# The first row numbers of the expert block are loaded at the end of the routing block

## What was changed

The function that loads the records of a tile moves out of the expert block and takes its buffers as arguments. Its buffers and semaphores are made ahead of all blocks. SyncE waits for the scatters at the end of the routing block and issues there the eight loads of the first two tiles, which were the first that it issued in the expert block.

```diff
+def load_rows(eng, d, s, to, loaded):
+    n = SLOT_TILE // P
+    eng.dma_start(to[:, 0:n].rearrange("p j o -> p (j o)"),
+                  d["slots"][bass.ds(s, n * P), :].rearrange("(p j) o -> p (j o)", p=P)).then_inc(loaded, 16)
+    eng.dma_start(to[0:SLOT_TILE - n * P, n], d["slots"][bass.ds(s + n * P, SLOT_TILE - n * P), :]).then_inc(loaded, 16)
...
             for b in range(2):
                 sp.wait_ge(s_xns[b], 16 * NCH // 2)
 
+            sp.wait_ge(s_scat, 16 * TOP * TT)
+            for to, loaded in ((keep["rows_g"], keep["gather_rows_loaded"]), (keep["rows_i"], keep["scatter_rows_loaded"])):
+                for b in range(2):
+                    load_rows(sp, d, b * REGION, to[b], loaded[b])
...
             n = bound(sp)
-            first, second = (0, 0), (1, 2 * REGION)
-            for b in range(2):
-                load_rows(first, b, rows_g, s_rg)
-            for b in range(2):
-                load_rows(first, b, rows_i, s_ri)
             for b in range(2):
                 sp.wait_ge(s_xg[b], 48)
-                load_rows(second, b, rows_g, s_rg)
+                load_rows(sp, d, (2 + b) * REGION, rows_g[b], s_rg[b])
```

More of the change, by code:

```diff
@@ L1422, in experts @@
         c_d_p = sb("c_d_p", [P, 2, D], F32R)
-        rows_g = [sb(f"rows_g{b}", [P, 3, 2], I32) for b in range(2)]
-        rows_i = [sb(f"rows_i{b}", [P, 3, 2], I32) for b in range(2)]
         x_g = [sb(f"x_g{b}", [P, 3, D]) for b in range(2)]
@@ L1435, in experts @@
         yb = [gu[1]] + [pb(f"y{j}", [P, D]) for j in range(2)]
-        s_rg = [sem(f"gather_rows{b}_loaded") for b in range(2)]
-        s_ri = [sem(f"scatter_rows{b}_loaded") for b in range(2)]
+        rows_g, rows_i, s_rg, s_ri = (keep[n] for n in ("rows_g", "rows_i", "gather_rows_loaded", "scatter_rows_loaded"))
         s_wgh, s_wgl = sem("w_gu_high"), sem("w_gu_low")
@@ L1469, in pair_of @@
                 return (entry(it, 0, CHUNKS - 1), entry(it, 1, (E_N - 2) * REGION + REGION - SLOT_TILE))
[L1471 to L1478, removed]
-            n = bound(sp)
-            first, second = (0, 0), (1, 2 * REGION)
-            for b in range(2):
-                load_rows(first, b, rows_g, s_rg)
-            for b in range(2):
-                load_rows(first, b, rows_i, s_ri)
+            n = bound(sp)
             for b in range(2):
                 sp.wait_ge(s_xg[b], 48)
-                load_rows(second, b, rows_g, s_rg)
+                load_rows(sp, d, (2 + b) * REGION, rows_g[b], s_rg[b])
             sp.wait_ge(s_wgl, 1)
@@ L1498, in _ @@
                     wait_apart(sp, s_xg[b], it * 48 + 96, one)
-                    load_rows(later, b, rows_g, s_rg)
+                    load_rows(sp, d, later[1] + b * REGION, rows_g[b], s_rg[b])
                     e = after[0] * 2 + 1 if b == 0 else later[0] * 2
@@ L1511, in _ @@
                     wait_apart(sp, s_ys[b], it * 48 + 48, one)
-                    load_rows(after, b, rows_i, s_ri)
+                    load_rows(sp, d, after[1] + b * REGION, rows_i[b], s_ri[b])
             rows, lists, stored = (sp.to_reg(v) for v in (n * 32 + 64, n * 32 + 32, n * 48))
@@ L1784, in adaln_moe_kernel @@
         }
+        for n in ("gather", "scatter"):
+            keep["rows_" + ("g" if n == "gather" else "i")] = [sb(f"{n}_rows{b}", [P, 3, 2], I32) for b in range(2)]
+            keep[f"{n}_rows_loaded"] = [ctx.enter_context(nc.semaphore(f"{n}_rows{b}_loaded")) for b in range(2)]
         keep["late_loaded"] = ctx.enter_context(nc.semaphore("late_wmod_loaded"))
```

## The computation

```python
h = _layernorm(x) * (1 + ca) + sa
x = x + ga * _L0_attn_ref(h, Wqkv_w, Wqkv_b)
h = _layernorm(x) * (1 + cb) + sb
w, sel = _routing(h, gate_w)                       # top 4 of 32, weights sum to 1
cw_large = zeros((T, 32)).at[rows, sel].add(w)
cw_small = zeros((T, 16)).at[rows, sel // 2].add(w)
large = sum over e of (silu(h @ Wg[e]) * (h @ Wu[e]) * cw_large[:, e]) @ Wd[e]
small = the same with cWg, cWu, cWd and cw_small
return x + gb * (large + 0.05 * small)
```

## The kernel as it stood

| what | value |
|---|---|
| time, median of 3 runs | 1500.46 us (1500.3 to 1502.2) |
| the profiled execution: its time, its span | 1501.22 us, 1499.5 us |
| PE busy, of the span | 1375.6 us (92%) |
| DVE, ACT, POOL busy | 960.3, 649.7, 491.0 us |
| mean DMA rate over the span | 121 GB/s |
| median time from issue to landing of a scatter into `slots` | 2.1 us |
| granted TensorE clock, 920 to 944 us | 0.50 |
| granted TensorE clock, 944 to 963.3 us | 0.87 |

### Profiler output for the unedited kernel

One profiled execution on the slowest core, in us unless ns is written; L12 is line 12 of the kernel. 1 busy time (PEld: TensorE's weight loads), 2 busy tenths in 40 slices (PEclk: granted clock), 3 DMA queues, 4 the chain that ended last, 5 costly groups with the idle time before them and its releaser, 6 DMA issues. The chain is left out here.

```text
span 1499.5 us, 21924 instructions
## 1 busy us (share of the span) xinstructions
PE 1375.6 (92%) x7193; PEld 836.2 (56%) x7193; DVE 960.3 (64%) x1564; ACT 649.7 (43%) x1190; POOL 491.0 (33%) x517
## 2 busy tenths in 40 slices
PE   8899997999999999999999820999999999999995
PEld 6344453434444434444434310788888888888884
DVE  2777756666666666666668781566766766666664
ACT  2222211555555555555554301445445444455452
POOL 0222130113121111111111775344545454444544
PEclk9999985999999999999999965899999999999998
DMA  9434251823233131313002430667777777777766
GB/s 299 156 106 148 71 142 41 176 55 66 64 101 72 43 80 35 85 29 85 2 2 85 130 104 19 162 162 180 186 170 170 172 179 192 193 172 187 184 163 161
DMA packets 110783, 180.96 MB, mean 121 GB/s; under 512 B 32354, under 2 KB 59490, under 8 KB 106498
## 3 DMA queue, kind: packets, MB, share of 16 engines
q1 hardware_dynamic: 89826, 136.85, 33.4%
q0 software_dynamic: 20896, 43.34, 14.3%
HBM read 131.52 MB, written 48.09 MB: 120 GB/s over the span
## 5 line engine op out<-in xcount | busy, mean ns | idle before, releaser
L917 DVE TENSOR_REDUCE max_part<-m_bank 128x2 f32<-128x1024 f32 (+2 forms) x320 | 326.0, 1061 | 211.1 <-PE m_bank L1215 147.6
L894 ACT ACTIVATE probs<-s_bank 128x512 f32<-128x512 f32 (+3 forms) x640 | 307.4, 533 | 278.9 <-PE s_bank L1256 278.1
L1274 PE MATMUL o_bank<-probs,v_all 128*33 128x512 f32 (+3 forms) x1280 | 266.2, 537 | 0.0
L1256 PE MATMUL s_bank<-q_st,k_st 98*128 98x512 f32 (+3 forms) x640 | 229.6, 433 | 3.8 <-ACT probs L894 3.8
L1551 POOL DMA_INDIRECT out<-y_sb,rows_i x96 | 168.8, 1758 | 196.0 <-DVE y_sb L1664 172.0
L1256 PEld LDWEIGHTS s_bank<-q_st,k_st 98*128 98x128 f32 x640 | 106.0, 190 | 150.0 <-issue 78.5
L1734 PE MATMUL gu<-x_p,w_gu_p 128*128 128x320 f32 x1152 | 176.5, 311 | 2.8 <-DVE x_p L1634 2.8
L1734 PEld LDWEIGHTS gu<-x_p,w_gu_p 128*128 128x128 f32 x1152 | 173.8, 190 | 7.5 <-DVE x_p L1634 3.0
L812 POOL TENSOR_SCALAR_AFFINE_SELECT probs<-probs 128x256 f32<-128x256 f32 x128 | 52.0, 406 | 292.2 <-ACT probs L894 290.9
L1529 POOL DMA_INDIRECT x_g<-x_norm,rows_g x102 | 105.6, 1035 | 102.6 <-PE gu L1715 52.4
L1274 PEld LDWEIGHTS o_bank<-probs,v_all 128*33 128x33 f32 x1280 | 61.3, 110 | 117.9 <-issue 105.3
(11 more groups left out here) (186 smaller groups left out, 1802.2 us busy)
## 6 DMA issues: line engine op xcount, KB each, us to landing
w_gu<-in_w_gu SPq DMA_DIRECT2D x35, 768.0 KB, 6.1
q_st<-qk_parts SPq DMA_DIRECT2D x48, 256.0 KB, 7.7
k_st<-qk_parts SPq DMA_DIRECT2D x48, 256.0 KB, 7.9
w_d<-in_w_d SPq DMA_DIRECT2D x35, 256.0 KB, 6.9
w_d<-in_w_d SPq DMA_DIRECT2D x70, 128.0 KB, 8.2
c_gu<-in_w_gu_s SPq DMA_DIRECT2D x17, 512.0 KB
qk_parts<-part_hi SPq DMA_DIRECT2D x32, 256.0 KB, 2.5
qk_parts<-part_lo SPq DMA_DIRECT2D x32, 256.0 KB, 2.8
```

The source lines that it names most:

```text
L894: nc.scalar.activation(probs[:, blk % KEEP_P, q0:], s_bank[:, h, q0:], ACT.Exp, scale=DH ** -0.5).then_inc(s_exp, 1)
L917: nc.vector.tensor_reduce(max_part[:, :, i, c], m_bank[:, u % 2, :, 0:w], AX.X, ALU.max).then_inc(s_red, 1)
L1256: nc.tensor.matmul(s_bank[:, h, q0:], k_st[s][h][:, (kt + j) * P:(kt + j + 1) * P], q_st[s][h][:, c * CH + q0:(c + 1) * CH], start=True, s ...
L1274: last = nc.tensor.matmul(o_bank[64 * h:64 * h + DH + 1, c % 2, q0:], v_all[:, kt + j, 2 * st + h, :], probs[:, (4 * n + 2 * j + h) % KEEP ...
```

## On the chip

Change in run time: -0.29%.

The changed kernel takes 1497.02 us (median of 22 runs, 1490.81 to 1504.25) against 1500.87 us before (22 runs, 1497.05 to 1503.33). The ratio is 0.9971 with a 95% interval of 0.9961 to 0.9981: faster by 2.9 to 5.9 us.

What follows compares the result with a forecast made beforehand. The prediction took TensorE's chain, and the serial path ahead of its first transpose, to bound the kernel. Removing 4.1 plus about 1.1 us, or 5.2 us, gave 1495.4 us, 8 times in 10 between 1493.8 and 1498.8.

Steps and rivals of the forecast that it cites:

- TensorE is the chain to the end, so an earlier start counts one for one: Expert block from its first transpose at 937.49: TensorE never idles in the chain, so an earlier start shortens the kernel equally.
- SyncE's issues of the eight loads fit beside GpSimd's own end: End of routing block: SyncE's 4.8 us of issues end near 924.6, before the next block begins near 925.4 to 926.
- I take it: End of routing block: some 5.5 us after the last scatter's landing were inferred to be GpSimd's end after indirect transfers.
- The row numbers no longer take 4.1 us: Start of expert block: 4.1 us from SyncE's first load (926.31) to GpSimd's first gather (930.38) leave the path.
- The gathers run ahead of VectorE's splits, worth about 1.1 us: First tile of the expert block: gathers no longer run beside VectorE's weight splits, saving about 1.1 us.
- the ceiling of 1.4 us: First tile's three gathers: the most they were estimated to gain by running ahead of VectorE's weight splits, up to 1.4 us.
- Nothing else changes: Rest of the kernel: the forecast's sum held only the row-number and gather terms, with no gain elsewhere.
- The sum: Whole kernel: 4.1 us for the row numbers plus about 1.1 us for the gathers, or 5.2 us saved.

## Review

### Why the prediction was right, and where its terms were off

The main cause of the 3.9 us (1500.87 to 1497.02 us) is that the loads of the gathers' row numbers run beside GpSimd's 5.285 us DRAIN, its closing instruction at the end of the routing block, where every other engine waits anyway, instead of behind it. From the last scatter to TensorE's first transpose the kernel took 19.84 and 19.78 us in two traces before and 16.19 and 16.17 us in two after. With only the gathers' lists moved it took 16.26 us; with SyncE's transfers doubled, so that they no longer fit beside the DRAIN, 20.10 us.

- *TensorE is the chain to the end, so an earlier start counts one for one.* This held up to the last two or three tiles: TensorE has no wait between tiles in either kernel, and the 3.6 us of the start lie inside the interval of the measured gain (2.9 to 5.9 us). It did not hold for the tail. In five of the eight traces, the profiled one of the kernel before among them, the chain that ended last leaves TensorE 38 to 51 us before the end. It goes through gathers, then through a load of a small expert's down weights for a further pair (10.4 to 12.4 us), ScalarE's split behind that load and the last scatter-adds. Both kernels do this in some traces and not in others, so it blurs the gain and doesn't explain it. Two pieces of that chain in the kernel before (start us, us, what):

```profile
1471.33 12.36 DMA c_d<-in_w_d_s
1483.72 1.06 ACT c_gu_p L1572
```

- *SyncE's issues of the eight loads fit beside GpSimd's own end.* This held, with the room that the forecast gave it (0.8 us forecast, 0.7 us measured): 4.32 us of issues (917.73 to 922.05, where 4.8 us were forecast) and 0.37 us for its own end. The inference was drawn from a gap in which no engine worked; the trace of before already had the instruction itself, the DRAIN of 5285 ns from 919.9, which would have turned "I take it" into a reading.
- *The row numbers no longer take 4.1 us.* This term was too large: it is 3.3 us. I took it that GpSimd would gather as soon as the block starts. It first loads its loop bound and sets up the gather, which starts 0.84 us after ScalarE's first work, where 4.16 us stood before.
- *The gathers run ahead of VectorE's splits, worth about 1.1 us.* This term was too large by about as much, and is the one furthest off for its size: it is 0.35 us (7.11 us from first gather to first transpose before, 6.76 us after). Two of the three gathers ran free (0.99 and 0.95 us), but the third started at 927.51, just behind a split that had started at 927.18, and took 2.20 us. With the splits held back until the gathers had landed it took 0.91 us and the stretch 5.74 us, 1.37 us under the 7.11 of before; so the ceiling of 1.4 us was right. Started 0.84 us earlier, with the block, the third gather would have been issued at about 926.7, ahead of the split; this wasn't tried. The Trainium skill, on the page "SBUF — State Buffer", section "Who interferes with whom", says that a VectorE instruction with two SBUF inputs contends with a GpSimd instruction that reads SBUF, and that the second to issue is blocked until the first is through. The trace agrees for the gather: the split ends at 928.94 and the gather 0.77 us later, at 929.71, not far from the 0.91 us that it took alone. It doesn't show the other direction: VectorE's next split starts at 928.85, behind the gather's start, and takes 1.22 us beside it, as long as a split of this size takes with no gather beside it (1.22 us, where the splits were held back).
- *Nothing else changes.* A term was missing: TensorE's steady tile takes 16.747 instead of 16.786 us, 1.2 us over 30 tiles, in both traces of each kernel. It is 16.747 us again with GpSimd's wait left out, with the splits held back, and with only the gathers' lists moved. It is spread thin: no piece of the chain within a tile differs by more than about 0.01 us (60 matmuls take 8.80 and 8.79 us). I suspect the addresses of the buffers, which the new ones may shift; doubling SyncE's transfers, which adds buffers at the same place, gave 16.767 us ((1449.94 - 963.71) / 29). That addresses are the reason wasn't tried and stays open.
- *The sum.* 5.2 us were forecast, 3.85 us measured between the medians. The traces add up to 3.65 us at the start and 1.2 us in the tiles, 4.9 us, which is inside the interval too. The over-sized terms (1.5 us together) and the missing one (1.2 us) nearly cancel, which is luck. The time of 1497.02 us is 1.6 us above the 1495.4 us that were forecast, and within the range.

The rest of the 10.4 us between the two profiled spans is no part of the change. The last scatter starts between 915.5 and 918.7 us in traces of one and the same kernel. The first tile takes 19.36 us in one trace of the kernel before and 18.54 us in the other; TensorE enters it at a granted clock of 0.50, which is 1.2 GHz, after 44 to 49 us without work, and how much of the tile passes before the clock rises to 2.4 GHz varies: over the tile it is 0.87 in the first of these traces and 0.91 in the other. The tail behind the start of the last tile takes 29.2 to 29.7 us in the three traces without the late weight load in their last chain and 30.5 to 32.6 us in the five with it. Nothing uses the weights of that further pair, and ScalarE waits for them (3.10 us in the profiled run of before).

### What to carry to other kernels

Before a wait at the start of a stage is moved, look at the end of the stage ahead: which engine ends last, how long its closing instruction takes, and how much work of the others fits beside that. Here 4.7 us of SyncE's work was free, and what went over that room cost its full length (4.6 us more of issues, less 0.7 us of room, made it 3.9 us later). When something is started earlier, look again at what it now runs beside: three gathers started 3.3 us earlier, and the last of them still met the VectorE instruction that slows it.

### What the runs showed of the hardware

- GpSimd's DRAIN at the end of a block took 5.285 us, the same to the ns, in all seven traces in which GpSimd had waited for its indirect transfers; at the end of a block without such transfers, and with other GpSimd work, it took 0.051 us. Begun early, while scatters were still being issued, it ended 5.3 us behind the end of the last issue (one trace). SyncE's DRAIN took 0.37 us directly behind four, eight or sixteen transfers and 0.007 us where the last was long issued.
- The Trainium skill, on the page "Perfetto Trace Analysis", section "DMA Instruction — SWDGE (GPSIMD)", says that the profiled end of a transfer issued by GpSimd is the end of writing its descriptors, not of moving the data. The trace agrees: with VectorE's splits held back the third gather shows 0.91 us, and TensorE's wait for its rows ends 3.16 us after its start.
- A gather of rows by GpSimd took 0.91 to 0.98 us alone and 2.20 us when a 1.76 us VectorE tensor_tensor had started 0.33 us ahead of it.
